# A four-layer graph-network and expert stack: loads, weight splits and semaphore offsets of the first loop's opening put in another order

### What is the reference?

```python
q = heads(x @ Wq); k = heads(x @ Wk); v = heads(x @ Wv)          # x: layernorm of the input
scores = jnp.einsum('bhnd,bhmd->bhnm', q, k) / sqrt_dk
scores = jnp.where(mask, scores, -jnp.inf)
attn = jax.nn.softmax(scores, axis=-1)
out = jnp.einsum('bhnm,bhmd->bhnd', attn, v).transpose(0, 2, 1, 3).reshape(b, n, d)
x = x + jax.nn.relu(out) @ Wo
```

### What does the change do?

The semaphore offsets are given by three engines at once (TensorE, ScalarE, GpSimd), the twelve events that the opening waits for first, at the head of TensorE's share. GpSimd makes the identity and the constants before its share; two index constants are made after the first loop. The loads are put in another order, with a semaphore for the first two weights and another for the three later ones. DVE splits Wq and Wk before it waits for the turned z, and Wv and the gate weight after; TensorE waits for the first two splits before q and k, and for all four before v. The moments of graph 1 move ahead of the first graph layer's weights, and the second half of these (attention vector 1, its split, the bias) moves to frame 0, behind `row_max1(2)`.

```diff
+        first_events = [vec_link, x_loaded[0], var_ready, rstd_ready, z_ready, z_turned, zT_ready, zT_lo_ready,
+                        adj_loaded[0], mask_ready, x_loaded[1], qk_made]
+        later_events = [e for e in events if e not in first_events]
...
 # sync
-            for g in range(2):
-                load(0, g)
-            for dst, src in ((wq_sb, wq), (wk_sb, wk), (wv_sb, wv), (wo_sb, wo)):
+            sp.dma_start(x_in[0][:, :, :], tiles(x[0])).then_inc(x_loaded[0].sem, 16)
+            for dst, src in ((wq_sb, wq), (wk_sb, wk)):
                 sp.dma_start(dst[:, :, :], src.rearrange("(c p) n -> p c n", p=P)).then_inc(weights_in, 16)
-            sp.dma_start(gw_sb[:, :, :], gate_w[0].rearrange("(c p) n -> p c n", p=P)).then_inc(weights_in, 16)
+            sp.dma_start(x_in[1][:, :, :], tiles(x[1])).then_inc(x_loaded[1].sem, 16)
+            sp.dma_start(adj_in[0][:, :, :], tiles(adj[0])).then_inc(adj_loaded[0].sem, 16)
+            sp.dma_start(wv_sb[:, :, :], wv.rearrange("(c p) n -> p c n", p=P)).then_inc(late_weights_in, 16)
+            sp.dma_start(gw_sb[:, :, :], gate_w[0].rearrange("(c p) n -> p c n", p=P)).then_inc(late_weights_in, 16)
+            sp.dma_start(adj_in[1][:, :, :], tiles(adj[1])).then_inc(adj_loaded[1].sem, 16)
+            sp.dma_start(wo_sb[:, :, :], wo.rearrange("(c p) n -> p c n", p=P)).then_inc(late_weights_in, 16)
...
 # gpsimd
-            for e in events:
-                pool.sem_inc(e.sem, e.n)
             nc.gpsimd.memset(ident[:, :], 0.0).then_inc(s_pool, 1)
...
-            nc.gpsimd.iota(chunk_base_i[:, :], pattern=[[TT // CH * P, CH], [0, TOP]], base=0,
-                           channel_multiplier=0).then_inc(s_pool, 1)
...
             nc.gpsimd.memset(minus_half[:, :], -0.5).then_inc(consts_ready, 1)
+            for e in later_events[3::4]:
+                pool.sem_inc(e.sem, e.n)
...
 # scalar
+            for e in later_events[1::4] + later_events[2::4]:
+                act.sem_inc(e.sem, e.n)
...
 # tensor
+            for e in first_events + later_events[0::4]:
+                pe.sem_inc(e.sem, e.n)
             pe.wait_ge(consts_ready, 1)
...
                     if not has(0):
-                        pe.wait_ge(weights_in, 5 * 16)
-                        pe.wait_ge(setup_step, 8)
+                        pe.wait_ge(setup_step, 4)
...
                     pe.wait_ge(q_kept.sem, q_kept.now(j, h + 1))
+                    if not has(0):
+                        pe.wait_ge(late_weights_in, 3 * 16)
+                        pe.wait_ge(setup_step, 8)
...
 # vector
+            def first_layer_att(a):
+                setup(nc.vector.tensor_tensor(att_tmp[:, :, :], w1_sb[:, :, :],
+                                              att_b[:, a, :].unsqueeze(1).broadcast_to([P, KD, H1 * F1]), ALU.mult))
+                setup(nc.vector.tensor_reduce(watt[:, :, a * H1:a * H1 + H1],
+                                              att_tmp[:, :, :].rearrange("p c (h f) -> p c h f", f=F1),
+                                              AX.X, ALU.add))
...
-                for a in range(2):
...
+                first_layer_att(0)
                 parts(w1_sb, w1_hi, w1_lo)
+
+            def split_first_layer_rest():
+                first_layer_att(1)
                 parts(watt, watt_hi, watt_lo)
...
                 if has(1):
+                    if not has(0):
+                        v.wait_ge(weights_in, 2 * 16)
+                        split_weights(0, (wq_sb, wq_hi, wq_lo), (wk_sb, wk_hi, wk_lo))
                     v.wait_ge(zT_ready.sem, zT_ready.now(j, h + 1))
                     low_part(zT_lo[h][:, :, :], z_turn(0), zT_hi[h][:, :, :], SPLIT).then_inc(zT_lo_ready.sem, 1)
                     if not has(0):
-                        split_weights()
+                        v.wait_ge(late_weights_in, 3 * 16)
+                        split_weights(2, (wv_sb, wv_hi, wv_lo), (gw_sb, gw_hi, gw_lo))
+                        v.wait_ge(x_loaded[g].sem, x_loaded[g].now(i + 1))
+                        moments(link, g, x_in[g], var_ready.sem)
                         split_first_layer()
...
                 if has(0):
                     row_max1(2)
+                    if not has(-1):
+                        split_first_layer_rest()
...
-                if has(2):
+                if has(2) and (has(0) or not has(1)):
                     v.wait_ge(x_loaded[g].sem, x_loaded[g].now(i + 1))
                     moments(link, g, x_in[g], var_ready.sem)
```

More of the change, by code:

```diff
@@ L299, in bass_gnn_ffn_stack @@
         weights1_in = sem("weights1_in")
+        late_weights_in = sem("late_weights_in")
         weights2_in = sem("weights2_in")
@@ L569, in _ @@
             frames(frame, pool)
+            nc.gpsimd.iota(chunk_base_i[:, :], pattern=[[TT // CH * P, CH], [0, TOP]], base=0,
+                           channel_multiplier=0).then_inc(s_pool, 1)
+            nc.gpsimd.iota(spare_i[:, :], pattern=[[P, ST]], base=NTOK, channel_multiplier=1).then_inc(s_pool, 1)
+            pool.wait_ge(s_pool, 5)
+            nc.gpsimd.tensor_copy(chunk_base[:, :], chunk_base_i[:, :]).then_inc(s_pool, 1)
+            nc.gpsimd.tensor_copy(spare[:, :], spare_i[:, :]).then_inc(s_pool, 1)
             pool.wait_ge(s_step, BM_COLMAX)
@@ L1254, in low_part, with split_weights @@
                                                       op1=ALU.subtract)
[L1256 to L1259, removed]
+            def split_weights(first, *triples):
+                for n, (full, hi, lo) in enumerate(triples, first):
                     nc.vector.tensor_scalar(hi[:, :, :], full[:, :, :], SPLIT, None, ALU.mult).then_inc(setup_step, 1)
```

### What does the profiler show before the change?

One profiled execution on the slowest core, in us unless ns is written; L12 is line 12 of the kernel. 1 busy time (PEld: TensorE's weight loads), 2 busy tenths in 40 slices (PEclk: granted clock), 3 DMA queues, 4 the chain that ended last, 5 costly groups with the idle time before them and its releaser, 6 DMA issues.

```text
span 1611.5 us, 38683 instructions
## 1 busy us (share of the span) xinstructions
PE 1488.4 (92%) x12390; PEld 1075.7 (67%) x12390; DVE 1290.6 (80%) x4209; ACT 1126.5 (70%) x3247; POOL 462.2 (29%) x318
## 2 busy tenths in 40 slices
PE   4999999999999999899748999999999999999997
PEld 2778888888888887444336666666666666666663
DVE  5899999999989997585126888888888888888886
ACT  2877777878877887243267777777777777777761
POOL 1111121111111120010343543543443453354320
PEclk9999999999999998899979999999999999999999
DMA  3112112221221212668452222222222222222100
GB/s 112 47 66 72 65 65 69 77 75 65 65 65 65 72 54 67 217 206 225 136 163 75 77 74 79 78 72 79 84 67 85 85 72 78 79 78 72 60 21 20
DMA packets 108307, 136.27 MB, mean 85 GB/s; under 512 B 16938, under 2 KB 78410, under 8 KB 107996
## 3 DMA queue, kind: packets, MB, share of 16 engines
q1 hardware_dynamic: 86172, 109.46, 21.3%
q10 hardware_dynamic: 21440, 24.52, 5.0%
q0 software_dynamic: 640, 1.60, 0.3%
HBM read 91.84 MB, written 43.71 MB: 84 GB/s over the span
## 4 chain that ended last, share of the span: by engine, by line
PE 54%; DVE 27%; issue 9%; ACT 5%; DMA 3%; POOL 1%; DVEq 1%; ACTq 0%; POOLq 0%; SPq 0%
PE big L1099 15%; PE work L891 9%; PE big L891 7%; DVE masked L1319 5%; PE big L943 4%; DVE probsT_lo L1253 4%; DVE x L1607 3%; PE big L902 3%; PE big L885 3%; DVE z L1248 2%; DVE stats L1238 2%; PE turn L956 2%; ACT probsT_hi L676 2%; PE work L968 2%; PE turn L1115 2%
## 5 line engine op out<-in xcount | busy, mean ns | idle before, releaser
L711 ACT ACTIVATE probs<-masked,negmax 128x256 f32<-128x256 f32 x512 | 253.9, 510 | 31.1 <-DVE negmax L1319 31.1
L1581 DVE SCALAR_TENSOR_TENSOR acc<-big,coef_low,acc 128x256 f32<-128x256 f32 x448 | 216.6, 484 | 47.9 <-PE big L1099 33.4
L552 POOL TENSOR_TENSOR rstd<-var,minus_half 128x2 f32<-128x2 f32 x96 | 68.0, 708 | 623.3 <-DVE var L1244 623.2
L1319 DVE CUSTOM_DVE_ANT_0 masked<-big,mask_nm 128x256 f32<-128x256 f32 x512 | 186.3, 420 | 31.2 <-issue 11.6
L658 POOL TENSOR_TENSOR wide_masked<-wide,mask_ds 128x1024 f32<-128x1024 f32 x64 | 184.6, 2910 | 19.7 <-issue 9.6
L1253 DVE SCALAR_TENSOR_TENSOR probsT_lo<-turn,probsT_hi 128x512 f16<-128x512 f32 x256 | 164.6, 684 | 15.3 <-ACT probsT_hi L676 14.8
L676 ACT ACTIVATE probsT_hi<-turn 128x512 f16<-128x512 f32 x256 | 139.8, 601 | 21.9 <-PE turn L956 21.8
L1099 PE MATMUL big<-ew_hi,z_hi 128*128 128x512 f16 x512 | 152.9, 380 | 0.4 <-DVE acc L1581 0.3
L1099 PE MATMUL big<-ew_lo,z_hi 128*128 128x512 f16 x512 | 152.7, 380 | 0.0
L1099 PE MATMUL big<-ew_hi,z_lo 128*128 128x512 f16 x512 | 152.7, 380 | 0.0
L943 PE MATMUL big<-kT,qT 32*128 32x256 f32 x1024 | 146.3, 406 | 2.8 <-DVE v_lo L1253 2.3
(11 more groups left out here) (265 smaller groups left out, 3508.7 us busy)
## 6 DMA issues: line engine op xcount, KB each, us to landing
xl_dram<-xl ACTq DMA_DIRECT2D x27, 520.0 KB, 5.2
xl<-xl_dram SPq DMA_DIRECT2D x27, 520.0 KB, 3.6
wide<-asrc_dram SPq DMA_DIRECT2D x27, 512.0 KB, 4.0
x_in<-in_x_dram SPq DMA_DIRECT2D x32, 256.0 KB, 2.7
adj_in<-in_adj_dram SPq DMA_DIRECT2D x32, 256.0 KB, 2.9
x_keep<-in_x_dram SPq DMA_DIRECT2D x32, 256.0 KB, 2.8
x_dram<-x SPq DMA_DIRECT2D x32, 256.0 KB, 2.1
zt_dram<-z2T SPq DMA_DIRECT2D x32, 256.0 KB, 2.0
```

Of the source, the lines that this page charges most:

```text
L711: ins = nc.scalar.activation(probs[u % 2][:, k, :], masked[u % 2][:, k, :], ACT.Exp, bias=negmax[g][:, u, k:k + 1], scale=-1.0, accum_out= ...
L1319: ins = nc.vector.tensor_tensor_reduce(masked[u % 2][:, k, :], big4(0 if u == 0 else 1)[:, k, :], mask_nm[g][:, k % 2, :], -1.0, -2 * MASK ...
L1581: ins = nc.vector.scalar_tensor_tensor(out=acc[cg][:, t, :], in0=bank[t][:, b * D:b * D + D], scalar=coef_low[cg][:, t, 2 * two + b:2 * tw ...
```

### How long did it take before?

| | |
|---|---|
| median of 3 executions | 1616.2 us (1616.06 to 1617.09) |
| profiled execution, its own time | 1613.21 us |
| its span | 1611.5 us |
| busy: PE, DVE, ACT, POOL | 92%, 80%, 70%, 29% |
| mean granted TensorE clock | 0.979 |

### Faster or slower?

New time over old: 0.9924, so faster.

| | before | changed |
|---|---|---|
| median of the first timing, 4 executions each | 1616.64 us (1616.06 to 1618.55) | 1604.07 us (1602.38 to 1604.74) |
| ratio, 95% interval | | 0.9924 (0.9906 to 0.9942) |
| profiled execution | 1613.21 us | 1602.38 us |
| its span | 1611.5 us | 1600.6 us |
| busy PE, DVE | 92%, 80% | 93%, 81% |

The account below looks back on a forecast made before the run. The prediction took the opening's serial chain up to graph 0's v_lo as the bound: v_lo 9.1 us earlier, less 0.8 us overrun in frame 0, gives 8.3 us and 1607.9 us, range 1605.0 to 1611.0.

Parts of the forecast that it names:

- GpSimd, not the variance, holds up the first normalisation; 5.3 us come off: Opening: variance ready at 5.08 us, taken up by GpSimd only at 10.34; sharing offsets takes 5.3 us off the z chain.
- The splits of Wq and Wk fit in front of the low part of the turned z: Opening: both splits fit in the 1.90 us wait ahead of zT_lo, which ends near 9.6 us instead of 14.8.
- VectorE's queue then sets the low part of v, 9.1 us earlier: Opening: splits and moments until about 13.8 us, half the graph layer's weights 4.5 more; v_lo near 18.3, not 27.40.
- V's chain over TensorE and ScalarE gives the same time within a few tenths: Opening: v's own chain over TensorE and ScalarE allows v_lo at the same time as VectorE's queue, near 18.3 us.
- The moved half overruns the idle 3.78 us in frame 0, the frame of the first scores, by 0.8 us: Frame 0, in front of probsT_lo: the moved 2.5 and 2.05 us exceed VectorE's idle 3.78 us, giving back 0.8 us.
- The granted clock is a remote danger: Later slices: shifted start puts a 40 us slice or two at 0.7, not 0.9; some 12 us lost, 1620 us; slower 0.03.
- the sum: Whole kernel: 9.1 us gained at v_lo minus 0.8 us overrun in frame 0 makes 8.3 us, 1607.9 us.
- Nothing later makes up for it, so the gain reaches the end: Loop behind the opening: it cannot make up for the opening, so what that loses or gains should reach the end.
- the term for everything behind the opening: Rest of the program after frame 0: no gain or loss of its own in the 8.3 us; range 1605.0 to 1611.0 us.

### Why was the prediction right about the cause and wrong about the range?

The kernel became faster because the scores of graph 0, which nothing could precede, start earlier: the last piece that they need, the low part of v, began at 18.68 us and not at 27.40. That is the main cause, and three runs show its parts. With the semaphore offsets alone on three engines that piece came 3.75 us earlier (1612.4 us in all), with the order of loads and splits alone 4.85 us (1613.0), and with both 8.72. With the second half of the graph layer's weights put back into the opening it came at 22.94 (1612.1 us in all).

Point by point, for the first trace of the changed kernel:

- *GpSimd, not the variance, holds up the first normalisation; 5.3 us come off.* Right: 5.06 us. GpSimd had been giving offsets until 7.50 us, and then making constants; now it waits 3.20 us for the variance.
- *The splits of Wq and Wk fit in front of the low part of the turned z.* Right: that wait of 1.90 us is gone, and the low part ends near 9.6 us as forecast.
- *VectorE's queue then sets the low part of v, 9.1 us earlier.* Right in kind, 0.4 us too large. Its queue reached the graph layer's weights at 13.81 us, as forecast (13.8), in part by luck: the later weights landed at 10.58 us and not near 11, and then VectorE waited 0.46 us for the bias load, which no term had. The first half of the weights took 4.87 us and not 4.5: W1's high part took 1.05 us where it had taken 0.69. Why is open; GpSimd's second mask ran beside it (14.25 to 16.84 us), but in a second trace of the same kernel such a mask ran beside it and it took 0.69.
- *V's chain over TensorE and ScalarE gives the same time within a few tenths.* Wrong, without effect: the high part of v was ready at 17.16 us, 1.5 us before the low part began.
- *The moved half overruns the idle 3.78 us in frame 0, the frame of the first scores, by 0.8 us.* Right: it took 4.51 us, the wait behind it was gone, the operation behind it came 7.10 us earlier where TensorE's work that feeds it came 7.68 earlier, so some 0.6 us of overrun; with the half put back, the frames stood 4.06 us earlier than before and not 7.4.
- *The granted clock is a remote danger.* This is where the sum lacked a term. TensorE idles 2.90 us ahead of the first scores, the clock fell to half just as they began, and they took 2.10 us instead of 1.16: 0.94 us of the gain lost. Three traces of the changed kernel had this row at 2.10, 1.16 and 1.81 us.
- *Nothing later makes up for it, so the gain reaches the end.* Right as a rule: from the 4th to the 62nd of GpSimd's 96 normalisation operations, over 500 us, the two first traces kept a distance of 7.4 us at both ends. But something later adds to it or takes from it at random, and that broke the range.

The step that failed is the term for everything behind the opening, which the prediction put at nothing with a range of 3 us around it: that the rest of the program takes the same time in every execution, so that the gain of the opening is the gain of the whole, and that a time which had come out at 1616.06 to 1617.09 us in three executions is known to 1 us. A later change of the granted clock was priced only as a loss (some 12 us), never as scatter both ways. What the runs showed instead: 62 executions of the kernel before range from 1611.71 to 1622.89 us, and two medians of it, of 25 and 10 executions, were 1616.86 and 1620.37. The executions with the higher mean granted clock are the faster ones, by about 1.5 us for each 0.001.

Two things in the traces make the spread. The granted clock falls at other places: one such fall is a step of about 1.7 us in the normalisation marks, and two traces of the kernel before, identical up to the second mark within 0.01 us, were 1.80 us apart at the fourth. And the bridge between the two loops (routing and the first products of the graph layer) took from 220.99 to 231.10 us in eight traces, with 220.99 and 229.62 in the very same kernel. Between these two, small routing copies through DRAM made VectorE wait 3.3 and 6.1 us, 7.4 and 10.1 us, and TensorE 3.5 and 7.7; in the longest bridge these waits were no longer than usual, and its mean granted clock was 0.87, against 0.91 in the shortest. Which of the two starts it is open.

The Trainium skill, page "TensorE: Matmul & The Clock Gate", section "Part 1: The HAM clock gate", says that the chip's observation of TensorE's activity runs free and doesn't begin anew with a kernel, so that the same kernel has more or fewer slow matmuls from run to run. These traces agree in part: behind the same 2.90 us of idle time the same scores took 2.10 us in one trace and 1.81 in another; where they took 1.16, TensorE had idled only 1.83 us.

So the first timing, 12.6 us faster, caught the changed kernel with good luck: its one traced execution, the fastest of the four, had the shortest bridge of all eight, and the four had a mean clock of 0.978, where all executions of this kernel have 0.976. The same kernel gave ratios of 0.9924, 0.9919 and 0.9964 in three timings, of 4, 4 and 12 executions (12.6, 11.9 and 6.1 us between the medians). Over all of them it is 9.5 us faster, and 9.4 between the means of the two kernels at the same mean clock, close to the 8.3 of the sum. That the excess of 4 us in the first timing is scatter is shown as far as the bridge goes, by the 8.6 us between two traces of one kernel, and fits the clock; it is not shown for the three executions without a trace. Why the third timing lies further from the two others than the intervals allow (it was on another chip than the second, where the kernel before took 1616.1 us, and 1616.9 on the second's) is open, and so is whether the new opening makes the bridge longer on the whole, which five of six traces of edited kernels would fit.

### What carries over to other kernels?

In an opening, look for what each engine does before its first useful instruction: semaphore bookkeeping and constants on one engine were 5 us of a serial chain here, and work that the first pieces don't need belongs into the first idle gap behind them, measured by that gap's length. Each of two cuts of a serial chain stops at the next wait (here a load for the one, another engine's chain for the other), so cost each from where that wait ends; here they gave 3.75 and 4.85 us alone and 8.72 together. And before a change of half a per cent is judged, or a range for it is given, the spread of the kernel itself has to be known from more than three executions; marks in the trace tell the change's own stretch from the rest.

### What did the runs show of the hardware?

- Giving a semaphore offset cost the engine that did it some 67 to 83 ns (estimated from starts): GpSimd's 81 came before its first constant at 7.50 us, which starts at 0.80 us without them (6.7 us, 83 ns each); ScalarE's 34 moved its first instruction from 0.80 to 3.09 us (67 ns each), and to 3.27 in two other traces of the changed kernel (73).
- The length of a spell of half clock differs between executions of the same instructions, by some 3.8 us (estimated from the clock column) around 55 us in the kernel before, and the later marks keep the step.
- VectorE's wait for one small copy through DRAM and back was 3.3 us in one execution and 6.1 us in another of the same kernel.
- VectorE's 128x1024 split of W1 took 1.05 us in three traces and 0.69 in five, and GpSimd's mask beside it 2.38 to 3.01 us in those three, where the first two masks of the kernel before took 1.96 and 1.94. Both at work together isn't enough for it: in two of the five the split ran entirely within a mask, and neither was slower. What decides is open.
- In eight traces of five kernels the bridge between the loops took 220.99 us at a mean granted clock of 0.91, 224.19 at 0.89, and 226.25 to 231.10 at 0.88 or 0.87.
